# Graph attention over a dense adjacency: self edges from the diagonal, quarter scans, and a wider merge

### Which function is being tuned?

```python
x = x + gnn(layernorm(x), adj)
#   h = (x @ W.T).reshape(n, 8, 32);  s_src, s_dst: one number per node and head
#   attn[i, j] = leaky_relu(s_src[i] + s_dst[j] + adj[i, j] * We + be, 0.2) where adj[i, j] > 0, else -inf
#   out[i] = sum_j softmax_j(attn[i, j]) * h[j] + x @ Wr.T + br
x = x + ffn(layernorm(x))
#   sw = softmax((x @ W_x.T + b_x) @ W_slice.T / temp) over 64 slices, 8 heads
#   st = sw.T @ fx / sum(sw);  ot = mix(st) on 64 x 512;  out = (sw @ ot) @ out_w.T + out_b
```

### Which lines change?

`K` goes from 16 to 17 codes, with slot 0 for the self edge. Its value is read by one strided transfer of the diagonal (8192 single elements) in the first stage, and its row of the table by a plain transfer per tile. The diagonal is taken out of the folded codes: by a multiplication of 128 merged columns with a 0/1 mask for 10 of 16 tiles, by a narrow matmul with a negated diagonal for the other 6. GpSimd gathers 9 rows and the spare one. VectorE's scan takes the maxima of four quarters of 256 columns, then of the 32 leaders, and looks both groups of 8 up in the folded row. 2560 columns are merged instead of 2048, so 11 matmuls of 512 are left. VectorE's order puts the whole scan first, the softmax of tile i-2 later. The checks on twins and sums are done once for all tiles at the end. ScalarE's sum is cut in two parts with the exponentials between them. `EXC` goes from 3 to 2.

```diff
-K = 16
+K = 17
...
-PAIRS = 2
...
-EXC = 3
+SUM_AT = 5120
+EXC = 2
...
+QUARTERS = 4
+QW = FW // QUARTERS
+SPAN = 512
+PRE_BLOCKS = 5
+APART = 5
...
+        diagonal = t["adj"].rearrange("a b -> (a b)")[0:(N - 1) * (N + 1) + 1:N + 1].rearrange("(t p) -> p t", p=P).unsqueeze(2)
...
+                    sp.dma_start(code[:, :, 0:1], diagonal, allow_slow_non_contiguous=True).then_inc(consts_in, 16)
...
+                        def load_self(tile):
+                            n = tile % NEARS
+                            wait(sp, summed, (tile - NEARS) * NG + 1)
+                            sp.dma_start(near[:, n * SLOTS, :], node_table[tile * P:(tile + 1) * P, :]).then_inc(self_in[n], 16)
+                        sp.wait_ge(cleared, 1)
+                        load_self(0)
...
+                        DIRECT = [b for b in range(2 * FOLDS) if not (b < PRE_BLOCKS or 0 <= b - 2 * APART < PRE_BLOCKS)]
+                        PARTS = len(DIRECT) + PRE_BLOCKS
+                        def order(tile):
+                            own = tile * P // SPAN
+                            return sorted([(b, False) for b in DIRECT], key=lambda x: x[0] != own) + [(b, True) for b in range(PRE_BLOCKS)]
                         def fold(tile, parts):
-                            u = tile % 2
+                            u, blocks = tile % 2, order(tile)
                             for n in parts:
-                                j, side = divmod(n, 2)
-                                at = slice(side * 512, (side + 1) * 512)
+                                block, merged = blocks[n]
+                                side = block % 2
                                 if n == 0:
                                     pe.wait_ge(adj_in[u], (tile // 2 + 1) * 16)
...
+                                    wait(pe, scanned, (tile - 1) * SCAN)
+                                if n == len(DIRECT):
+                                    pe.wait_ge(prefolded, tile + 1)
+                                g = block // 2 + (APART if merged else 0)
+                                src = half[:, u, :] if merged else adj[:, u, :]
+                                same = [m for m in range(PARTS) if blocks[m][0] % 2 == side]
+                                mm = pe.matmul(p_f[u][:, side * SPAN:(side + 1) * SPAN], fold_diag[:, g * P:(g + 1) * P],
+                                               src[:, block * SPAN:(block + 1) * SPAN], start=n == same[0], stop=n == same[-1])
+                                if n == 0 and not is_merged(tile):
+                                    pe.wait_ge(negated, unmerged(tile) + 1)
+                                    at = tile * P % FW
+                                    mm = pe.matmul(p_f[u][:, at:at + P], fold_diag[:, g * P:(g + 1) * P], minus[:, u, :],
+                                                   start=False, stop=False)
...
                             if folds:
                                 fold(i + 1, range(0, 2))
-                            if 0 <= i - 2 < NT:
-                                bring_back(i - 2)
                             if i >= 3:
                                 add_up(i - 3)
                             if i < NT:
                                 find_offsets(i)
                             if folds:
-                                fold(i + 1, range(2, 5))
+                                fold(i + 1, range(2, len(DIRECT)))
+                            if 0 <= i - 2 < NT:
+                                bring_back(i - 2)
                             if i < NT:
                                 send_columns(i)
                             if folds:
-                                fold(i + 1, range(5, 8))
+                                fold(i + 1, range(len(DIRECT), PARTS - 2))
                             if 0 <= i - 2 < NT:
                                 give_weights(i - 2)
                             if folds:
-                                fold(i + 1, range(8, PARTS))
+                                fold(i + 1, range(PARTS - 2, PARTS))
...
+                        def sum_edges(tile, part):
+                            at = (slice(0, SUM_AT), slice(SUM_AT, N))[part]
+                            act.wait_ge(counted, 3 * tile + 1)
+                            nc.scalar.activation(seen[:, at], adj[:, tile % 2, at], ACT.Abs,
+                                                 accum_out=totals[:, part, tile:tile + 1]).then_inc(counted, 1)
...
+                                sum_edges(i + 1, 0)
                             if i >= 2:
                                 exponentials(i - 2)
                             if i + 1 < NT:
-                                sum_edges(i + 1)
+                                sum_edges(i + 1, 1)
...
-                                for k in range(k0, k1):
+                                for k in range(max(k0, 1), k1):
...
+                        def scan_row(tile):
+                            u, at = tile % 2, tile * SCAN
+                            first, second = code[:, tile, 1:9], code[:, tile, 9:17]
+                            dve.wait_ge(folded, tile + 1)
+                            for c in range(QUARTERS):
+                                ins = v.max(leaders[:, 0, 8 * c:8 * c + 8], p_f[u][:, c * QW:(c + 1) * QW])
+                            ins.then_inc(scanned, 1)
+                            dve.wait_ge(scanned, at + 1)
+                            v.max(first, leaders[:, 0, :]).then_inc(scanned, 1)
+                            dve.wait_ge(scanned, at + 2)
+                            v.match_replace(leaders[:, 1, :], first, leaders[:, 0, :], 0.0).then_inc(scanned, 1)
+                            v.max_index(place[:, u, 1:9], first, p_f[u][:]).then_inc(scanned, 1)
+                            dve.wait_ge(scanned, at + 3)
+                            v.max(second, leaders[:, 1, :]).then_inc(scanned, 1)
+                            dve.wait_ge(scanned, at + 5)
+                            v.max_index(place[:, u, 9:17], second, p_f[u][:]).then_inc(scanned, 1)
...
-                            v.scalar_tensor_tensor(half[:, u, :], adj[:, u, 0:PAIRS * FW], 2.0 ** (16 * (FOLDS - PAIRS)),
-                                                   adj[:, u, (FOLDS - PAIRS) * FW:N], ALU.mult, ALU.max).then_inc(prefolded, 1)
+                            width, far = PRE_BLOCKS * SPAN, APART * FW
+                            ins = v.scalar_tensor_tensor(half[:, u, :], adj[:, u, 0:width], 2.0 ** (16 * APART),
+                                                         adj[:, u, far:far + width], ALU.mult, ALU.max)
+                            if not is_merged(tile):
+                                ins.then_inc(prefolded, 1)
+                                return
+                            ins.then_inc(merged_raw, 1)
+                            at = tile * P % (APART * FW)
+                            dve.wait_ge(merged_raw, tile + 1 - unmerged(tile))
+                            v.tensor_tensor(half[:, u, at:at + P], half[:, u, at:at + P], apart[:], ALU.mult).then_inc(prefolded, 1)
+                        def negate_self(tile):
+                            if is_merged(tile):
+                                return
+                            wait(dve, folded, tile - 1)
+                            v.tensor_scalar(minus[:, tile % 2, :], ident[:], code[:, tile, 0:1], -1.0, ALU.mult, ALU.mult).then_inc(negated, 1)
...
-                                v.scalar_tensor_tensor(edge[:], code[:, u, :], 0.0, value[:].bitcast(F32), ALU.is_gt, ALU.mult,
-                                                       accum_out=found[:, T]).then_inc(decoded, 1)
-                                v.scalar_tensor_tensor(twin[:, 0:K - 1], code[:, u, 0:K - 1], TINY, code[:, u, 1:K], ALU.max, ALU.is_equal,
-                                                       accum_out=twins[:, T]).then_inc(decoded, 1)
+                        def compare():
+                            scratch = half[:, 0, 0:NT * K].rearrange("p (t k) -> p t k", k=K)
+                            step = Steps(dve, compared)
+                            dve.wait_ge(decoded, NT * DECODE)
+                            dve.wait_ge(folded, NT)
+                            dve.wait_ge(counted, 3 * NT)
+                            step(v.tensor_tensor(total[:], totals[:, 0, :], totals[:, 1, :], ALU.add))
+                            step(v.tensor_scalar(scratch, code[:], 0.0, None, ALU.is_gt))
+                            step(v.tensor_reduce(listed[:], scratch, AX.X, ALU.add))
+                            step(v.tensor_tensor(scratch, scratch, value[:].bitcast(F32), ALU.mult))
+                            step(v.tensor_reduce(found[:], scratch, AX.X, ALU.add))
+                            step(v.scalar_tensor_tensor(scratch[:, :, 1:K - 1], code[:, :, 1:K - 1], TINY, code[:, :, 2:K], ALU.max, ALU.is_equal))
+                            step(v.tensor_reduce(twins[:], scratch[:, :, 1:K - 1], AX.X, ALU.add))
...
```

(76 more changed lines are left out.)

75 lines of the change are left out of this document (20 added, 55 removed).

### What does the profiler show before the change?

One profiled execution on the slowest core, in us unless ns is written; L12 is line 12 of the kernel. 1 busy time (PEld: TensorE's weight loads), 2 busy tenths in 40 slices (PEclk: granted clock), 3 DMA queues, 4 the chain that ended last, 5 costly groups with the idle time before them and its releaser, 6 DMA issues. The chain is left out here.

```text
span 1939.9 us, 24801 instructions
## 1 busy us (share of the span) xinstructions
PE 1708.0 (88%) x5994; PEld 1038.1 (54%) x5994; DVE 1598.5 (82%) x4485; ACT 1252.0 (65%) x1715; POOL 1192.7 (61%) x1015
## 2 busy tenths in 40 slices
PE   7996899999999999999999999648877878763998
PEld 6883455555555555555555555434333534432786
DVE  5664899999999999999999999868999999525121
ACT  2337988888888888888888888317766565321000
POOL 2333787787787877787888787742264746600620
PEclk9998999999999999999999999869999999866899
DMA  6676889898888889888989889323332411130475
GB/s 194 197 266 235 330 337 352 344 347 333 341 332 342 341 342 350 343 343 335 344 330 344 337 344 349 89 89 143 117 127 80 150 47 63 45 131 1 138 212 172
DMA packets 137275, 468.13 MB, mean 241 GB/s; under 512 B 26296, under 2 KB 87903, under 8 KB 128630
## 3 DMA queue, kind: packets, MB, share of 16 engines
q1 hardware_dynamic: 88450, 361.11, 48.9%
q0 software_dynamic: 38256, 96.42, 15.3%
q10 hardware_dynamic: 10448, 9.26, 1.4%
HBM read 436.57 MB, written 52.04 MB: 252 GB/s over the span
## 5 line engine op out<-in xcount | busy, mean ns | idle before, releaser
L714 POOL DMA_INDIRECT near<-node_table,column x640 | 794.4, 1241 | 210.3 <-issue 189.2
L616 PE MATMUL p_f<-adj,fold_diag 128*128 128x512 f32 x1024 | 487.2, 610 | 9.6 <-PEq L322 9.4
L680 ACT ACTIVATE seen<-adj 128x8192 bf16<-128x8192 f32 x64 | 450.0, 7031 | 39.3 <-DMA adj<-in_adj 28.3
L685 ACT ACTIVATE seen<-adj 128x8192 bf16<-128x8192 f32 x64 | 449.0, 7015 | 0.1
L629 PE MATMUL p_o<-near,ident 128*128 128x256 f32 x1280 | 296.2, 387 | 0.0
L616 PEld LDWEIGHTS p_f<-adj,fold_diag 128*128 128x128 f32 x1024 | 186.5, 193 | 199.4 <-issue 189.0
L629 PEld LDWEIGHTS p_o<-near,ident 128*128 128x128 f32 x1280 | 242.0, 193 | 31.2
L616 PE MATMUL p_f<-half,fold_diag 128*128 128x512 f32 x512 | 234.4, 600 | 0.0
L1258 ACT ACTIVATE ex<-logit,top 128x64 f32<-128x64 f32 x536 | 178.6, 336 | 20.2 <-DVE top L1185 19.8
L1424 POOL TENSOR_TENSOR slice_sum<-slice_sum,sw 128x512 f32<-128x512 f32 x66 | 85.2, 1290 | 171.9 <-DVE sw L1195 171.7
L552 DVE TENSOR_TENSOR near<-near,w 128x1280 f32<-128x1280 f32 x128 | 190.4, 1488 | 0.1
(11 more groups left out here) (311 smaller groups left out, 2877.6 us busy)
## 6 DMA issues: line engine op xcount, KB each, us to landing
adj<-in_adj SPq DMA_DIRECT2D x64, 4096.0 KB, 14.6
slice_weights_t<-sw_t SPq DMA_DIRECT2D x67, 256.0 KB, 2.0
big<-slice_weights_t SPq DMA_DIRECT2D x67, 256.0 KB, 3.0
near<-node_table,column POOLq DMA_INDIRECT x640
node_table<-row_out SPq DMA_DIRECT2D x64, 132.0 KB, 3.1
resid<-residual_rows SPq DMA_DIRECT2D x64, 132.0 KB, 2.9
x_rows<-resid SPq DMA_DIRECT2D x64, 128.0 KB, 1.7
x<-x_rows SPq DMA_DIRECT2D x8, 1024.0 KB, 5.6
```

Of the source, the lines that this page charges most:

```text
L616: mm = pe.matmul(p_f[u][:, at], fold_diag[:, g * P:(g + 1) * P], src, start=j == 0, stop=j == FOLDS - PAIRS - 1)
L680: nc.scalar.activation(seen[:], adj[:, u, :], ACT.Sign, accum_out=count[:, tile:tile + 1]).then_inc(counted, 1)
L685: nc.scalar.activation(seen[:], adj[:, u, :], ACT.Abs, accum_out=total[:, tile:tile + 1]).then_inc(counted, 1)
L714: pool.indirect_dma_start(out=near[:, n * SLOTS + k, :], out_offset=None, in_=node_table, in_offset=bass.IndirectOffsetOnAxis(ap=by, axis= ...
```

### How long did it take before?

| | before |
|---|---|
| median of 3 runs | 1944.82 us (1943.23 to 1948.71) |
| the profiled execution | 1941.73 us, span 1939.9 us |
| TensorE matmul busy | 1708.0 us (88%) |
| VectorE busy | 1598.5 us (82%) |
| ScalarE busy | 1252.0 us (65%) |
| GpSimd busy | 1192.7 us (61%) |
| HBM over the span | 252 GB/s |

### Faster or slower?

New time over old: 1.1249, so slower.

| | before | after |
|---|---|---|
| median | 1944.03 us (1941.18 to 1948.71) | 2187.06 us (2183.78 to 2189.89) |
| ratio | | 1.1249, 95% interval 1.1222 to 1.1276 |
| span of the profiled execution | 1939.9 us | 2183.6 us |
| up to the adjacency stage's first load of residual rows | 161.3 us | 162.0 us |
| from there to the slice stage's first load of x | 1114.4 us | 1401.8 us |

The kernel became 12.5% slower. The table splits the span at four instructions of the two traces. The slice stage with the mixing gave 42.6 us, more than forecast, and the adjacency stage lost 287.4 us. Between the first and the last adjacency load that SyncE issues inside that stage lie 61 tiles: 1022.6 us before, 16.76 us a tile, and 1303.5 us after, 21.37 us a tile.

What follows compares the result with a forecast made beforehand. TensorE and VectorE were taken to bound the adjacency stage, with the loads next, and VectorE the slice stage. Gains of 45 + 25 + 2 less 9 made 63 us: 1882 us, range 1850 to 1912.

Steps and rivals of the forecast that it cites:

- the bound from the buffers: Adjacency stage: a 4 MB load takes 14.6 us; two buffers with ScalarE's work leave about 15.4 us a tile.
- The strongest way to the other side: Adjacency: VectorE and TensorE wait for each other, over 1 us a tile; diagonal stalls first stage 20 us; 1965 us; slower 0.05.
- The tile of 15.8 us: Adjacency stage: a tile falls from 16.5 us by 0.7 to 15.8, 64 times, 45 us in all.
- 0.5 were to come back: Adjacency stage: of 1.3 us less, 0.5 returns as the undivided scan hides less of VectorE's latencies and TensorE round trips.
- the exceptional group less: Slice stage: 20 us of maxima and look-ups and about 12 more go; TensorE, 78 of 100, limits the gain to 25 us.
- TensorE's busy time: Adjacency stage: one of 12 folds less, 0.9 us a tile, less about 0.1 for the narrow matmul.
- The batched checks: End of the adjacency stage: checks done once for all tiles cost about 6 us.
- A delay by the diagonal's 8192 elements: First stage: single elements of the diagonal ahead of later loads cost a few us.
- The end: End of the kernel: a tile fewer there gives 2 us.

### Why was the prediction wrong?

The prediction was 1882 us; the kernel took 2187.06 us, where it took 1944.03 before.

**The main cause was not in the sum at all.** Rows of 128 nodes (a tile) are read from a table, and each node's own row, the self row, now comes by a plain transfer instead of a gather. This transfer is issued by SyncE, the engine that also issues the adjacency loads, and SyncE works in order. It waits until rows of the third-last tile have been added up, and TensorE adds them up only after it has begun to fold the next tile, which has to have landed. So the load after it cannot start until the one in flight has landed and 7.2 us more have passed (7.5 us on average in 600:900), and the load into one buffer no longer overlaps the work that frees the other. A tile went from 16.76 to 21.37 us; 61 times 4.61 is 281 us. The span lost 243.7 us, as other parts gave some of it back. Two runs show it from both sides: with that transfer issued one turn later, and everything else as changed, the kernel took 1905.29 us; with its wait alone added to the kernel before, it took 2196.65 us, where the kernel before took 1946.05 beside it.

**The step that failed first** is that the self transfer had no term: its cost was put at nothing, and its wait was not looked at, although the line with the wait stood in the diff. With it failed the bound from the buffers: I took 14.6 us of load and about 15 us of ScalarE's work, and from them a tile of at least 15.4 us. This supposes that a load starts when its buffer is free; what the runs showed in its place is a load that starts 7.2 us after the last has landed. (The figure does not follow from these two either: half of their sum is 14.8.)

**The strongest way to the other side** had VectorE waiting for TensorE's small matmuls and the diagonal stalling the first stage, at 1965 us. The waits came, 2.7 and 2.4 us a tile, but as consequences: they went away when the transfer was moved, and with the wait alone, in the old order, VectorE waited 2.9 and 1.6 us for the same two.

**The tile of 15.8 us was wrong even with the loads flowing.** It was reckoned from a tile of 16.5 us, which in fact took 16.76, less 1.3 us of VectorE's work, of which 0.5 were to come back; that makes 0.8, and 0.7 was used. With the transfer moved, the tile took 16.80 us, nothing saved. VectorE's busy time a tile (its share of 600:900 times the time between loads there) was 16.65 us before, 16.17 in the new order and 15.54 with the old order put back on both engines: the busy time can shrink by 1.1 us, and the new order gave 0.6 of it back. The work itself shrank by more than forecast: the durations of VectorE's records, added up, went from 20.6 us a tile to 19.0, the same in both orders, so those 0.6 us are overlap between neighbouring records that the new order lost. Another 0.5 us came back as idle time, most of it (0.4) a wait for the columns that TensorE sends. The old mix in its turn left VectorE waiting 1.3 us a tile for an offset that TensorE makes behind 4.5 us of adding up, and the kernel took 1923.9 us. With the merge placed over that wait and the mix kept, it took 1899.92 us. So each order lost in latency or in a wait what the shorter scan had won. That the lost overlap comes from dependent steps standing side by side fits the timelines and was not tested alone. With the self transfer moved and nothing else, the adjacency loads did not set the tile: no engine waited for one in 600 to 950 us. How near they are to a bound of their own at 16.5 us a tile, busy 0.91 of the time, stays open: no run reached it.

In the kernel before, 0.13 us after the start of a reciprocal of 0.20 us a step begins that does not wait for it; in the changed order, with the transfer moved, the next step needs the reciprocal and begins 0.23 us after its start. The Trainium skill, page "VectorE: DVE Perf Modes", section "The DRAIN you can't avoid", measured eight copies in the same time with a semaphore after each and with one after the last alone. No run here repeats that comparison; what the two timelines show for such short steps is that a step which waits for the last one starts after its end, and another one before it.

**The slice stage was sized too small.** 25 us were forecast for the exceptional group less and 42.6 us were gained from that stage through the mixing; with the third group put back that part grew by 48.1 us. I had held that TensorE, busy 78 of 100 us, limits the gain. But most of the gain did not lie beside TensorE's work on the tiles: it lay in the tail behind the last tile, where the last group is finished. The stores of the tiles' slice weights, ahead of those of the groups, show it before (L1446, three groups) and after (L1488, two):

```profile
1652.59 18.45 SPq L1446 DMA_DIRECT2D slice_weights_t<-sw_t  x6
...
1714.90 6.84 SPq L1446 DMA_DIRECT2D slice_weights_t<-sw_t  x3
...
1899.88 46.91 SPq L1488 DMA_DIRECT2D slice_weights_t<-sw_t  x11
...
1962.36 3.98 SPq L1488 DMA_DIRECT2D slice_weights_t<-sw_t  x2
```

From the end of the last tile's store to the first of a group 43.9 us passed before and 15.6 after. That tail gave 28 us of the 42.6.

**Small terms held.** TensorE's busy time fell by 0.7 us a tile with the transfer moved (16.43 to 15.75), where 0.8 was forecast. The batched checks cost 7.4 us on VectorE (1541.07 to 1548.43 us in the changed kernel's trace), and from the last adjacency load to the slice stage 83.7 us passed where 77.5 had, 6 as forecast (83.4 with the transfer moved). A delay by the diagonal's 8192 elements, forecast at a few us, is not seen: the adjacency stage's first load of residual rows comes at 161.5 to 162.9 us in the six traces with the diagonal, and at 161.3 and 162.8 in the two without. The end gained 1.9 us of 2. Together: 0.9 up to the first load of the stage, plus 281, plus 6, less 42.6, less 1.9, is 243 us.

### What carries over to other kernels?

A transfer costs its issuing engine its wait: before one is put into the queue that feeds the main buffers, ask which instruction fulfils its semaphore, and whether that instruction can run before the next main load has been issued. When all engines become idle together, look for a late issue rather than a slow engine, and read the gap from a landing to the next issue. Where a kernel's engines are all near their limit, taking work off one of them shows only if the order keeps covering its latencies and the other engines' answers.

### What did the runs show of the hardware?

TensorE's granted clock fell with the idle time: 1.00 in 300:600 before (2.4 GHz throughout), 0.90 after, a mean over both levels. These are stretches of the kernel after, behind the landing at 712.56 us, and of the one with the transfer moved, at the same place in a tile:

```profile
712.50:714.00 1.50, 1.42 (x2) 0.84 (x3) 1.47 (x4) 1.44 (x1) 0.00 (x0) 0.50 0.46 141
...
696.00:698.00 2.00, 2.00 (x8) 1.04 (x7) 1.93 (x5) 2.00 (x1) 1.70 (x2) 1.00 0.96 248
```

TensorE had stood still 3.8 us for the load ahead of 712.58 us and then ran at 0.50 (1.2 GHz). From there to the adding up, two folds and the narrow matmul took 3.44 us; with the transfer moved the same took 1.94 us, from 696.35 us on. So about 1.5 us of the 7.2 us gap is the clock, a consequence of the late load that makes the next one later still. An idle stretch did not bring the clock down every time: at two of the 14 landings in 600:900, at 648.10 and 733.83 us, TensorE had stood still 2.9 and 3.3 us, the clock was 1.00 in the 3 us behind, and the next load went out after 5.8 us. Over the kernel a direct fold record (a fold that reads the adjacency itself and not the merged half) had a mean of 734 ns after and 610 before.

A transfer of 8192 single elements with a stride of 32 KB, issued early in the first stage at 15.21 us, landed 7.4 us later. The issue behind it on SyncE lasted 5.2 us where it had lasted 0.43, and the one after that came at 20.96 us, as before (20.99). No delay of the later stages by it can be told from the spread between the traces.
